# A fused FFN, attention and gated FFN kernel on eight cores: loads issued one after another, other engines for two weight matrices, and an output product placed between two chunks

**Profiler page.** The page is one execution under the profiler, slowest core; times in us unless marked ns, Lnnn a source line. Parts: engine busy times, 40 slices in busy tenths (PEclk is TensorE's granted clock), DMA queues, the critical chain, the costliest instruction groups (busy, mean ns, idle before and its releaser), DMA issues.

```text
span 154.8 us, 3269 instructions; the slowest of 8 cores (151.9 to 154.8 us)
## 1 busy us (share of the span) xinstructions
PE 133.1 (86%) x926; PEld 99.3 (64%) x926; DVE 80.7 (52%) x198; ACT 91.4 (59%) x201; POOL 36.8 (24%) x72
## 2 busy tenths in 40 slices
PE   4849659999987889999999999887599677899993
PEld 1226449999963546566657655444299546799992
DVE  1463857660246849889966941022465467463011
ACT  3313888684256569849866849648253028997420
POOL 5160533000056580001413204140210223300000
PEclk9986975899999999999999999999999999999999
DMA  2999500000000000000000000000000000000001
GB/s 67 293 283 285 189 4 4 0 4 4 0 4 2 0 0 0 0 6 0 2 0 4 0 0 4 0 0 0 0 4 2 0 4 2 4 4 4 4 0 68
DMA packets 2613, 4.85 MB, mean 31 GB/s; under 512 B 672, under 2 KB 1056, under 8 KB 2592
## 3 DMA queue, kind: packets, MB, share of 16 engines
q1 hardware_dynamic: 2304, 4.30, 9.2%
q10 hardware_dynamic: 288, 0.27, 0.6%
HBM read 4.30 MB, written 0.26 MB: 29 GB/s over the span
## 4 chain that ended last, share of the span: by engine, by line
PE 64%; ACT 12%; DVE 8%; issue 7%; POOL 3%; DMA 3%; DVEq 0%; ACTq 0%; POOLq 0%
PE psum L367 22%; PE psum L837 9%; PE psum L401 6%; PE psum L871 6%; PE psum L797 5%; ACT wide L782 5%; PE psum L264 4%; DMA x<-in_x 3%; PE psum L770 2%; PE psum L281 2%; ACT g L289 2%; PE psum L799 2%; POOL ln_factor L171 2%; DVE hf L311 1%; DVE xn L180 1%
## 5 line engine op out<-in xcount | busy, mean ns | idle before, releaser
L367 PE MATMUL psum<-wide,h 128*128 128x256 f32 x256 | 34.2, 298 | 1.7 <-DVE hf L311 1.4
L367 PEld LDWEIGHTS psum<-wide,h 128*128 128x128 f32 x256 | 33.4, 206 | 2.2 <-issue 2.2
L806 DVE TENSOR_REDUCE neg_max<-psum 128x1 f32<-128x384 f32 (+3 forms) x44 | 25.7, 637 | 4.7 <-PE psum L799 4.2
L848 ACT ACTIVATE place<-psum 128x512 f32<-128x512 f32 x40 | 22.4, 617 | 9.6 <-PE psum L837 9.2
L797 PE MATMUL psum<-wide,qT 128*128 128x512 f32 (+1 forms) x44 | 18.0, 426 | 0.7 <-ACT qT L776 0.4
L859 POOL TENSOR_SCALAR_AFFINE_SELECT place<-place 128x512 f32<-128x512 f32 x16 | 10.0, 635 | 35.5 <-ACT place L848 35.5
L837 PE MATMUL psum<-qT,wide 128*128 128x384 f32 (+2 forms) x64 | 17.9, 356 | 0.3
L679 PE MATMUL psum<-zero 128*128 128x512 bf16 x50 | 16.4, 460 | 1.9 <-DVE ones L1094 1.9
L391 ACT ACTIVATE hy<-psum,scales 128x256 f32<-128x256 f32 x16 | 7.6, 475 | 8.8 <-PE psum L367 8.6
L281 PE MATMUL psum<-xT,w 128*128 128x256 f32 x32 | 9.7, 329 | 3.4 <-DVE hf L311 1.5
L837 PEld LDWEIGHTS psum<-qT,wide 128*128 128x128 f32 x64 | 10.3, 192 | 3.2 <-issue 2.8
(11 more groups left out here) (107 smaller groups left out, 214.8 us busy)
## 6 DMA issues: line engine op xcount, KB each, us to landing
raw_h<-in_ffn_h SPq DMA_DIRECT2D x4, 512.0 KB, 10.0
place<-in_attn_w SPq DMA_DIRECT2D x2, 256.0 KB, 9.3
raw_w<-in_ffn_w ACTq DMA_DIRECT2D x1, 256.0 KB, 5.2
x<-in_x SPq DMA_DIRECT2D x1, 256.0 KB, 4.7
raw_w<-in_ffn_w SPq DMA_DIRECT2D x1, 256.0 KB, 5.5
w<-in_ffn_w SPq DMA_DIRECT2D x1, 256.0 KB, 12.1
wa<-in_attn_qkvo SPq DMA_DIRECT2D x1, 256.0 KB, 11.0
iw<-in_attn_w SPq DMA_DIRECT2D x1, 256.0 KB, 9.7
```

The source lines that it names most:

```text
L367: last = pe.matmul(bank, w[:, k, cols], self.b.H[:, j, src, k, dp], start=(k == 0 and dp == HI), stop=(k == KC - 1 and dp == LO))
L806: v.tensor_reduce(neg_max[:, c % 2, i, r0:r0 + n], seen, AX_X, ALU.max, negate=True).then_inc(X.read["dve"], 1)
L848: act.activation(PT[:, c % 2, u], psum[:, score_bank(n), :], ACT.Exp, scale=SCALE).then_inc(exps, 1)
```

**Starting point.**

- time, median of 3 runs: 156.62 us (156.23 to 158.09)
- profiled execution, own time: 156.47 us
- its span, slowest core (core 3): 154.8 us
- spans of the other cores: 151.9 to 152.7 us
- PE, ACT, DVE, POOL busy: 86%, 59%, 52%, 24%
- chain that ended last, by engine: PE 64%, ACT 12%, DVE 8%, issue 7%, POOL 3%, DMA 3%
- granted TensorE clock by core: 0.965 to 0.989

**Reference program.**

```python
def ffn(x):                       # w1_w, w2_w, h1_w, h2_w, w3_w hold -1, 0, 1
    h = silu(tlin(x, w1_w, w1_s)) * tlin(x, w2_w, w2_s)          # 128 -> 512
    h = gelu(tlin(h, h1_w, h1_s))                                # 512 -> 512
    h = gelu(tlin(h, h2_w, h2_s))                                # 512 -> 512
    return tlin(h, w3_w, w3_s)                                   # 512 -> 128
def attn_block(x):                # rms norms, RoPE, 16 heads of 8, causal
    y = x + softmax(mask(q @ k.T / sqrt(8))) @ v @ wo.T
    h2 = rms_norm(y, norm2_w)
    return y + (silu(h2 @ w1.T) * (h2 @ w3.T)) @ w2.T            # inner gated FFN
x = x + 0.5 * ffn(layernorm(x))
x = x + attn_block(layernorm(x))
x = x + 0.5 * ffn(layernorm(x))
```

**Patch.** SyncE issues the loads of h1a, h1b, h2a and h2b only when w1, w2, h1a and h1b have landed. w2 is rounded on ScalarE (before: GpSimd) and its low bits reduced on VectorE (before: ScalarE), between the scalings of the two halves. The norm's base moves from GpSimd to VectorE (for the norm ln2 it stays on GpSimd). The w and h1 flags are made earlier, the h1 flag is read into its register between the chunks 1 and 2 of half 1, and the reductions of h1 lie elsewhere. In the inner FFN the output product of half 0, its addition and its moments come between the chunks 1 and 2 of half 1.

```diff
--- before.py
+++ after.py
@@ -153,6 +153,10 @@
         for i in self.tiles(j):
             last = self.nc.vector.bn_aggr(self.mv[:, i], self.stats[:, i])
         last.then_inc(self.moments, 1)
+        cols = slice(NTH * j, NTH * (j + 1))
+        dve.wait_ge(self.moments, j + 1)
+        self.nc.vector.tensor_scalar(self.base[:, cols], self.mv[:, cols, 1], self.a, self.b, ALU.mult,
+                                     ALU.add).then_inc(self.base_ready, 1)
 
     def act_squares(self, act, j, src, scratch):
 
@@ -161,12 +165,15 @@
                                   accum_out=self.mv[:, i, 1:2])
         last.then_inc(self.moments, 1)
 
-    def pool_factor(self, pool, j):
-
+    def pool_base(self, pool, j):
         cols = slice(NTH * j, NTH * (j + 1))
         pool.wait_ge(self.moments, j + 1)
         self.nc.gpsimd.tensor_scalar(self.base[:, cols], self.mv[:, cols, 1], self.a, self.b, ALU.mult,
                                      ALU.add).then_inc(self.base_ready, 1)
+
+    def pool_factor(self, pool, j):
+
+        cols = slice(NTH * j, NTH * (j + 1))
         pool.wait_ge(self.base_ready, j + 1)
         self.nc.gpsimd.tensor_tensor(self.factor[:, cols], self.base[:, cols], self.exponent[:, 0:NTH],
                                      ALU.pow).then_inc(self.factor_ready, 1)
@@ -449,8 +456,9 @@
 
     ring = cycle([2, 3, 4, 5, 6])
     uses = [(("xT", "ia", 0), "dve", 0)] + gated_uses("ia", 0, range(2), ring)
-    uses += [(("xT", "ia", 1), "dve", 1)] + gated_uses("ia", 0, range(2, KC), ring) + gated_uses("ia", 1, range(KC), ring)
-    uses += [(("iy", 0), "dve", 7), (("iy", 1), "dve", 1), (("xT", "a", 0), "dve", 0)]
+    uses += [(("xT", "ia", 1), "dve", 1)] + gated_uses("ia", 0, range(2, KC), ring)
+    uses += gated_uses("ia", 1, range(IY_AFTER), ring) + [(("iy", 0), "dve", 7)]
+    uses += gated_uses("ia", 1, range(IY_AFTER, KC), ring) + [(("iy", 1), "dve", 1), (("xT", "a", 0), "dve", 0)]
     uses += gated_uses("a", 0, range(2), ring) + [(("xT", "a", 1), "dve", 7)] + gated_uses("a", 0, range(2, KC), ring)
     uses += gated_uses("a", 1, range(KC), ring)
     for layer in ("h1", "h2"):
@@ -478,6 +486,7 @@
 KEEP_CLOCK = {"start": 12, "xT f": 2, "flag w": 4, "hT 0": 2, "qkv 1": 3, "hT 1": 2, "qkv 3": 5, "max": 6,
               "cT 0": 1, "wo 0": 2, "wo": 3, "xT ia": 4, "xT a": 4}
 Y_AFTER = 2
+IY_AFTER = 2
 
 MT_BEFORE, CONTEXT_AT, CONTEXT_READ_AT = 8, 5, 7
 KEY_ORDER = [0, 1, 3, 2]
@@ -592,8 +601,8 @@
             raw[name] = came[:, k:k + 2, :].rearrange("p k o -> p (k o)")
             split[name] = whole[:, k:k + 2, :].rearrange("p k o -> p (k o)").unsqueeze(1)
         source = {"iw0": "iw", "iw1": "iw"}
-        DVE_LOW, ACT_LOW = ["w1", "h1a", "h1b", "h2a"], ["w2", "h2b"]
-        ACT_HI, POOL_HI = ["w1", "h1b"], ["w2", "h1a"]
+        DVE_LOW, ACT_LOW = ["w1", "w2", "h1a", "h1b", "h2a"], ["h2b"]
+        ACT_HI, POOL_HI = ["w1", "w2", "h1b"], ["h1a"]
         DVE_HI = ["h2a", "h2b", "iw0", "iw1"]
         POOL_LO = ["iw0", "iw1"]
         act_hi, dve_hi = Events(sem("w_act_hi"), ACT_HI), Events(sem("w_dve_hi"), DVE_HI)
@@ -959,7 +968,8 @@
             def _(sp):
                 sp.dma_start(x[:, :, :].rearrange("p i d -> p (i d)"), x_in).then_inc(loaded["x"], 16)
                 sp.dma_start(raw["w2"], ffn_w12[1]).then_inc(loaded["w2"], 16)
-                for name, (t, k) in pieces.items():
+                for (name, (t, k)), landed in zip(pieces.items(), ("w1", "w2", "h1a", "h1b")):
+                    sp.wait_ge(loaded[landed], 16)
                     src = ffn_h[("h1", "h2").index(t)][:, k * HID:(k + 2) * HID]
                     sp.dma_start(raw[name], src).then_inc(loaded[name], 16)
                 sp.dma_start(w3[:, :, :].rearrange("p k o -> p (k o)"), ffn_w3).then_inc(loaded["w3"], 16)
@@ -1011,6 +1021,7 @@
                 for c in range(NG):
                     pool_mask(pool, c)
                 for j in range(HALVES):
+                    ln[2].pool_base(pool, j)
                     ln[2].pool_factor(pool, j)
                 for j in range(HALVES):
                     ln[3].pool_factor(pool, j)
@@ -1024,7 +1035,7 @@
                 act.wait_ge(dve_consts, 1)
                 act_table(act, ACT.Silu)
                 act_weights(act, "w1")
-                act_low_halves(act, "w2")
+                act_weights(act, "w2")
                 f1.act_xT(act, "a", 0, None)
                 f1.act_xT(act, "a", 1, None)
                 act.wait_ge(loaded["scales"], 16)
@@ -1096,19 +1107,20 @@
                 for j in range(HALVES):
                     ln[0].dve_moments(dve, j, xh[j])
                 dve_low_halves(dve, "w1")
-                for j in range(HALVES):
-                    ln[0].dve_normalise(dve, j, fb.xn[:, j], xh[j], True).then_inc(f1.xn_ready.sem, 1)
+                ln[0].dve_normalise(dve, 0, fb.xn[:, 0], xh[0], True).then_inc(f1.xn_ready.sem, 1)
+                dve_low_halves(dve, "w2")
+                ln[0].dve_normalise(dve, 1, fb.xn[:, 1], xh[1], True).then_inc(f1.xn_ready.sem, 1)
+                dve_flag(dve, "w")
                 f1.dve_xT(dve, "a", 0, None)
-                dve_flag(dve, "w")
                 f1.dve_xT(dve, "a", 1, None)
+                dve_low_halves(dve, "h1a")
                 dve.wait_ge(loaded["scales"], 16)
-                between = {(0, 0): "h1a", (0, 2): "h1b"}
                 for j in range(HALVES):
                     for c in range(KC):
                         f1.dve_gated(dve, j, c, scales[:, 1])
-                        if (j, c) in between:
-                            dve_low_halves(dve, between[j, c])
-                        if (j, c) == (1, 1):
+                        if (j, c) == (0, 1):
+                            dve_low_halves(dve, "h1b")
+                        if (j, c) == (0, 3):
                             dve_flag(dve, "h1")
                     f1.dve_gated_lo(dve, j, 3)
                 dve_low_halves(dve, "h2a")
@@ -1160,9 +1172,10 @@
                         if (j, c) == (0, 1):
                             f2.dve_xT(dve, "ia", 1, norms[:, 1:2])
                             dve_residual(dve, 1)
-                f2.dve_out(dve, "iy", 0, xh[0])
-                C.wait_read(dve, ("iy", 0))
-                ln[3].dve_moments(dve, 0, xh[0])
+                        if (j, c) == (1, IY_AFTER - 1):
+                            f2.dve_out(dve, "iy", 0, xh[0])
+                            C.wait_read(dve, ("iy", 0))
+                            ln[3].dve_moments(dve, 0, xh[0])
                 ln[3].dve_normalise(dve, 0, fb.xn[:, 0], xh[0], True).then_inc(f2.xn_ready.sem, 1)
                 f2.dve_out(dve, "iy", 1, xh[1])
                 C.wait_read(dve, ("iy", 1))
@@ -1191,18 +1204,17 @@
                 pe.wait_ge(ident_ready, 1)
                 f1.pe_xT(pe, "a", 0, ident[:, :])
                 pe_keep_clock(pe, "xT f")
+                pe_flag(pe, "w")
                 f1.pe_xT(pe, "a", 1, ident[:, :])
-                pe_flag(pe, "w")
                 pe_keep_clock(pe, "flag w")
                 inexact_w = pe_flag_value(pe, "w")
-                act_hi.wait(pe, "w1")
-                pool_hi.wait(pe, "w2")
+                act_hi.wait(pe, "w2")
                 f1.pe_gated_by_flag(pe, "a", 0, (w1, w2), (raw_w1, raw_w2), inexact_w)
-                f1.pe_gated_by_flag(pe, "a", 1, (w1, w2), (raw_w1, raw_w2), inexact_w, [0, 1])
                 A.wait_read(pe, ("xT", "a", 0))
                 pe_flag(pe, "h1")
+                f1.pe_gated_by_flag(pe, "a", 1, (w1, w2), (raw_w1, raw_w2), inexact_w, [0, 1])
+                inexact_h1 = pe_flag_value(pe, "h1")
                 f1.pe_gated_by_flag(pe, "a", 1, (w1, w2), (raw_w1, raw_w2), inexact_w, [2, 3])
-                inexact_h1 = pe_flag_value(pe, "h1")
                 pool_hi.wait(pe, "h1a")
                 act_hi.wait(pe, "h1b")
                 f1.pe_hidden(pe, "h1", 0, "a", h1, raw_h1, 0, inexact_h1)
@@ -1290,10 +1302,11 @@
                 f2.pe_gated(pe, "ia", 0, iw, SPLIT3, range(2))
                 f2.pe_xT(pe, "ia", 1, ident[:, :])
                 f2.pe_gated(pe, "ia", 0, iw, SPLIT3, range(2, KC))
-                f2.pe_gated(pe, "ia", 1, iw, SPLIT3)
+                f2.pe_gated(pe, "ia", 1, iw, SPLIT3, range(IY_AFTER))
                 pe.wait_ge(loaded["iw2"], 16)
-                for j in range(HALVES):
-                    f2.pe_out(pe, "iy", j, after_inner, iw2)
+                f2.pe_out(pe, "iy", 0, after_inner, iw2)
+                f2.pe_gated(pe, "ia", 1, iw, SPLIT3, range(IY_AFTER, KC))
+                f2.pe_out(pe, "iy", 1, after_inner, iw2)
                 f2.pe_xT(pe, "a", 0, ident[:, :])
                 C.wait_read(pe, ("iy", 0))
                 pe_keep_clock(pe, "xT a")
```

**Outcome.** The edit saved 1.2% of the run time.

The kernel with the change took 155.44 us (median of 20 runs, 153.44 to 157.99) against 156.44 us before (20 runs, 155.68 to 162.68), 0.994 of it by the medians. The comparison of the undisturbed executions gives a ratio of 0.9877 (95% interval 0.9847 to 0.9908); it leaves out 8 of the 20 executions of the changed kernel as over 1.5% above its fastest, the profiled one of 157.08 us among them. What makes the profiled execution long is on two of its cores, and the other six show the same stages without it.

The account below looks back on a forecast made before the run. The prediction took the change to act where TensorE waits for other engines, before the first FFN's hidden layer and between inner and last FFN: 156.6 - 2.4 (front) - 1.1 (back) = 153.1 us, range 150.8 to 155.8.

Parts of the forecast that it names:

- Paced loads land well ahead of their use and give or take nothing.: Weight loads of the first FFN: issued in turn, they land well before use, with no effect on the time.
- Opening: Second half's scaling before the first gated matmul: about half of 1.52 us without w2 rounding beside it, matmul 0.3 us earlier.
- Gated stage: First FFN's gated products: one of two h1 reductions (1.21 us each) leaves their path, counted as 0.4 us.
- the early read of the h1 flag: Before the first FFN's hidden layer: TensorE's 1.36 us idle, read as the flag's register load, goes; 1.2 us gained.
- Clock: First FFN's hidden layer: up to 2.8 us from a granted clock above 0.58, of which 0.5 us was counted.
- Back: Inner to last FFN: half 0's norm runs beneath two chunks after its output product; 1.1 us gained of 5.5.
- The sum: Whole kernel: 156.6 us less 2.4 us front and 1.1 us back gives 153.1 us.
- the front: First FFN up to and through its hidden layer: opening, gated stage, flag read and clock together gain 2.4 us.
- The way to the other side: TensorE, started early, stalls at the h2 or w flag and its clock falls: 2.8 us or more lost, 157.5 us.

**Why the forecast's direction and range held, and its size did not.**

**The outcome.** Forecast: 153.1 us, 3.5 us less. Measured: 155.44 us, 1.0 us less by the medians of all runs, 1.2% by the ratio. The main cause is that two real gains, each near 1%, were partly given back on single cores, where TensorE stood still for up to 3.57 us behind the paced weight loads, and eight cores are timed by the slowest. What it waited for is, by the timing, its own next instructions. With those loads issued at once again, the changed kernel took 153.88 us (ratio 0.9821 to the kernel before, 0.9764 to 0.9879, against 0.9877, 0.9847 to 0.9908, with the pacing). With the pacing kept, but the loads behind the hidden layers' weights held back until TensorE had passed the gated products, it took 152.99 us (0.9771, 0.9728 to 0.9814). In the changed kernel's trace the 16 KB instruction packet began 7.0 to 11.7 us after the first gated matmul; with the DMA engines free it began at 5.4 to 6.0 us on every core. The slowest core stood still for 3.57 us and the next one for 2.07 us. Only one execution of the changed kernel was profiled, so how often such a stop falls is not known; its 20 executions spread over 4.6 us, the seven of the 152.99 us kernel over 1.3 us.

**"Paced loads land well ahead of their use and give or take nothing."** This is the step that failed. From 8 to 30 us no core of the changed kernel shows TensorE, VectorE or ScalarE waiting for a weight load (GpSimd waited 1.1 to 3.0 us for h1a, with its result wanted 5 us later or more); what came late was, by the timing, code. The forecast looked at who reads the weights, and not at who shares the engines that move them. The pacing moved the end of the bulk from 18.6 to 22.2 us out to 21.9 to 25.9 us, over the moment at which TensorE asks for its next 16 KB. The Trainium skill, "Runtime: NRT & Kernel Launch", section "Instruction fetch mechanics", says that an engine's instructions are refilled in 16 KiB blocks over a DMA queue that its sequencer drives, and that a taken branch to a block not at hand stalls it. The page of this kernel agrees with the size: its q8 instruction queue moved 14 packets and 0.23 MB, about 16 KB each. A branch stands ahead of each chunk of the hidden layers. Whether the branches around the unused paths for inexact weights lengthen the fetch was not tried.

**Opening: 0.3 us from the first norm.** The forecast read a scaling of 1.52 us, which only the slowest core of that execution had; the other seven took 0.60 to 0.85 us, and the change brought all to 0.59. The first gated matmul came at 10.64 to 13.13 us where it was 10.89 to 13.14: on the latest core nothing was gained. Most of that spread is the landing of x, at 4.5 to 6.2 us in both. Counted from it, the first gated matmul came after 6.4 to 6.7 us on seven cores and 7.4 on the slowest before, and after 6.0 us on three cores and 6.9 to 7.0 on five in the changed kernel.

**Gated stage, 0.4 us, from one reduction of h1 less in the way of the products, and 1.2 us from the early read of the h1 flag.** Both are worth nothing at full clock. From the first gated matmul to the end of the second output product the kernel before took 29.04 to 29.05 us on the cores whose low clock lay at the start, and the changed kernel 29.09 to 29.41 us on four cores like them. TensorE starts the hidden layer sooner, 8.3 to 8.5 us after the first gated matmul and not 9.2, and then waits at the h2 flag, whose weights are tested by VectorE and ScalarE behind the same last products: from there to the second output product it takes 20.8 to 20.9 us and not 19.85. With the flag's read put back before the hidden layer in the 152.99 us kernel, TensorE idled 0.9 us there again on five cores and the time was 153.14 us. The forecast had named this wait and still counted the 1.2 us. It had also read the whole idle time of 1.36 us as the flag's register load: on that core the load itself took 0.31 us, and TensorE's sequencer spent most of the rest on semaphore checks and a branch behind it.

**Clock, 0.5 us, for a hidden layer that no longer runs at the low clock.** Right in kind and far too small. Before, five of eight cores showed a granted clock of 0.58 to 0.90 at 22 to 29 us, and the slowest core took 31.16 us for the stretch that took 29.05 at full clock. With the h1 reductions, the flag and its read moved ahead in the kernel before and nothing else, six cores showed 1.00 there, and the kernel took 154.96 us against 156.79, a ratio of 0.9873. Some 2.1 us of that stretch on the slowest core was clock. The low clock did not vanish: in the 152.99 us kernel five cores had 0.61 to 0.71 at 18 to 22 us and all eight 1.00 from 22 to 29, and there it cost nothing.

**Back, 1.1 us, from the inner output product of half 0 placed between two chunks of half 1.** Right in mechanism, 1.35 us in size: from the end of the first FFN to the last output product 107.9 us became 106.54 to 106.57 on all eight cores. With the interleaved output product alone it was 106.57 to 106.62 and the kernel took 154.77 us, so the norm base on VectorE gives at most 0.08 us in this stretch. Three cores that showed the low clock near 123 us before, at 108.8 us for this stretch, no longer do; the forecast had no term for that.

**The sum.** That the kernel without the stops measured 152.99 us, next to the 153.1 forecast, is luck in part: 1.6 us of the front were counted that are worth nothing, and the clock gave back about as much more than its 0.5 us.

**The way to the other side** was put on a stop at a flag with a fall of the clock behind it, 157.5 us. The profiled execution is of that size (157.08 us, with the clock at 0.73 and 0.70 around and after the stop), but the stop is in the middle of a layer, at an instruction block by its timing, and not at a flag.

**What to carry to other kernels.**

A load that waits for another moves traffic to a later time: ask what else uses the DMA engines then, and look for an engine's own instruction packets beside "issue" idle time between two chunks of one layer. If loads are paced, leave the gap where the engine with the longest code asks for its next block, as the 152.99 us kernel does. On eight cores read the spread between cores before the mean: a stop on one of them cancels a gain that all of them have. And look whether the slowest core's row is like the other seven before a term is built on it, as the 1.52 us scaling was not.

**What the runs showed of the hardware.**

- A stop of TensorE of up to 3.57 us, released by nothing in the trace, ended 1.3 to 1.5 us after a 16 KB packet of the instruction queue had moved. The packet itself took 0.9 to 1.2 us in the changed kernel; behind the paced loads it began up to 6.3 us later than with the DMA engines idle. A stop of up to 1.01 us cost nothing, as TensorE waits for a flag later in any case; one of 3.57 us cost 5 us.
- The granted clock fell without a long stop as well. At 0.58 for a window, most of it at 1.2 GHz and not 2.4, the hidden layer's first 32 matmuls took 6.52 us; at 1.00 they took 4.09 us on another core of the same execution. At 22 to 29 us it was under 1.00 on five of eight cores before and on none in the 152.99 us kernel, where five cores had 0.61 to 0.71 at 18 to 22 us instead. In the kernel before, gated products with gaps and 0.85 to 1.37 us of idle time went ahead of the hidden layer on all eight cores, also on the three that ran it at 1.00. What places the low clock was not settled.
- The low clock near 121 to 128 us (0.76) showed on 10 of 24 cores in the three kernels with the output products back to back, and on none of 40 in the five with the interleave.
- Two VectorE scalings of 128x128 took 1.52 us together on the core where GpSimd rounded w2 and then h1a beside them, 0.79 to 0.85 us on six cores where w2's rounding alone lay partly beside them, and 0.59 to 0.60 us with hardly any rounding beside them.
